# A graph layer on one core: the order of the first transfers, and what the engines do meanwhile

## The diff under test

The first round's indices are split on 32 partitions of 384 in place of 128 partitions of 96. The load of dst_row moves from ScalarE's queue to SyncE's, behind the broadcasts and h's stores, and w_row is asked for ahead of src_row. The first broadcast is cut in two, the fourth block by itself ahead of the other three; the second chunk's comes behind h's stores. An attribute load of the first round waits until its chunk's one-hot is made. On the engines, the three copies of turned tiles go from VectorE to ScalarE, what needs dst_row moves later, placing moves from the first chunk to the second, and TensorE's warm-up transposes are 4 and 6 where they were 2 and 2.

```diff
-    SHARE = EDGES_FIRST // P
+    SHARE = EDGES_FIRST // W            # tiles of the split: [W, SHARE], W = 32
...
-            def spread(i, j):
+            def spread(i, j, some=None):
+                blocks = some or quads(i, j)
+                loaded = extra_loaded if some and QUADS in some else lo_loaded[j]
...
-            spread(0, 0)
-            spread(0, 1)
+            spread(0, 0, range(QUADS, CBLOCKS))
+            spread(0, 0, range(QUADS))
             sp.wait_ge(h_ready, 1)
...
             sp.dma_start(last_nodes(h_dram), h_rows[WHOLE:LO_ROWS, 0:PART * H]).then_inc(h_stored, 16)
+            spread(0, 1)
+            load_rows(sp, dst_row, dst, dst_loaded)
...
-                    wait(sp, scattered[j], i)
+                    if first_round:
+                        sp.wait_ge(onehot_ready[j], 1)
+                    else:
+                        sp.wait_ge(scattered[j], i)
                     load_attr(sp, j, SKIP * GRP if is_last(i, j) else 0, TILES, edge_start(i, j), attr_loaded[j])
...
+            load_rows(act, w_row, weight.rearrange("e one -> (e one)"), weight_loaded)
             load_rows(act, src_row, src, src_loaded)
-            load_rows(act, dst_row, dst, dst_loaded)
-            load_rows(act, w_row, weight.rearrange("e one -> (e one)"), weight_loaded)
...
+            act.wait_ge(var_ready, 1)
+            nc.scalar.activation(stat[0:LO_ROWS, 3, :], stat[0:LO_ROWS, 2, :], ACT.Sqrt).then_inc(std_ready, 1)
             act.wait_ge(src_loaded, 48)
             nc.scalar.activation(srcf_row, src_row[:, ROW - BLOCK:ROW], ACT.Copy).then_inc(src_floats, 1)
-            act.wait_ge(var_ready, 1)
-            nc.scalar.activation(stat[0:LO_ROWS, 3, :], stat[0:LO_ROWS, 2, :], ACT.Sqrt).then_inc(std_ready, 1)
-            nc.scalar.activation(fifth, ...).then_inc(fifth_ready, 1)
+            act.wait_ge(first_tiles_turned, 3)
+            nc.scalar.copy(src_now ..., ids_turned).then_inc(first_ids, 1)          # were on VectorE
+            nc.scalar.copy(dst16[:, 0:R_FIRST, :] ..., tiles_turned).then_inc(first_tiles, 1)
+            nc.scalar.copy(w_now ..., weights_turned).then_inc(first_weights, 1)
...
+            nc.scalar.activation(fifth, ...).then_inc(fifth_ready, 1)               # behind src_t
+            def offset_dst():                                                       # dstf_row, was ahead of the loop
...
             def turn_weights():
+                act.wait_ge(first_ready, 1)
+                act.wait_ge(wcat_ready, 2)
...
                     weigh(0, 0)
+                    offset_dst()
+                    weigh(0, 1)
                     turn_dst()
-                    for j in range(1, AHEAD):
-                        weigh(0, j)
+                    weigh(0, 2)
...
+            def find_firsts():                                                      # less_first, was ahead of the table
+                dve.wait_ge(dst_loaded, 48)
...
             def make_first_one_hot():
-                dve.wait_ge(lo_loaded[0], 48)
+                dve.wait_ge(extra_loaded, 48)
...
                     for j in range(1, AHEAD):
                         find_hits(0, j)
+                    find_firsts()
...
                     if first_round and j == 0:
+                        split_ids()
+                    if first_round and j == 1:
                         place_blocks()
-                        split_ids()
-                    if j % PER == 0:
+                        find_places(i, 0, PER)
+                    if j % PER == 0 and not is_first(i, j):
                         find_places(i, j // PER, min(PER, n - j))
...
-            pe.wait_ge(src_floats, 1)
-            turn(srcf_row, 0, [src_turned], src_turns)
-            warm_up(2)
+            warm_up(4)
             pe.wait_ge(weight_loaded, 48)
             for c in range(HALVES):
                 turn(w_row, c, w_turned, w_turns)
-            warm_up(2)
+            pe.wait_ge(src_floats, 1)
+            turn(srcf_row, 0, [src_turned], src_turns)
+            warm_up(6)
...
-                    if first_round and j == 0:
+                    if first_round and j == 1:
                         turn_dst()
```

More of the change, by code:

```diff
@@ L133, in gnn_kernel @@
         one = sb("one", [1, 2], F32)
[L135 to L138, removed]
+        src_first = sb("src_first", [W, SHARE], I32)
+        part_first = sb("part_first", [W, 2, SHARE], F32)
+        lo16_first = sb("lo16_first", [W, SHARE], F16)
+        b16_first = sb("b16_first", [W, SHARE], F16)
         ids_first = sb("ids_first", [ROUND * GRP, P], I32)
@@ L230, in gnn_kernel @@
         less_start_ready, extra_onehot_ready = sem("less_start_ready"), sem("extra_onehot_ready")
+        extra_loaded = sem("extra_loaded")
         first_tiles, first_weights, first_ids = sem("first_tiles"), sem("first_weights"), sem("first_ids")
@@ L380, in stage_weights @@
                                  ].rearrange("p s t -> p (s t)")).then_inc(w_staged[u], 16)
-            def spread(i, j):
-                skipped = min(quads(i, j)) * BLOCK
-                end = (max(quads(i, j)) + 1) * BLOCK
+            def spread(i, j, some=None):
+                blocks = some or quads(i, j)
+                loaded = extra_loaded if some and QUADS in some else lo_loaded[j]
+                skipped = min(blocks) * BLOCK
+                end = (max(blocks) + 1) * BLOCK
                 first = i * (ROUND * CHUNK) + j * CHUNK + skipped
@@ L390, in spread @@
                                  lo_dram.rearrange("s e -> (s e)")[bass.ds(first, n)].rearrange(
-                                     "(o e) -> o e", o=1).to_broadcast([p1 - p0, n])).then_inc(lo_loaded[j], 16)
+                                     "(o e) -> o e", o=1).to_broadcast([p1 - p0, n])).then_inc(loaded, 16)
                 sp.dma_start(lo_bc[LO_ROWS:P, j, skipped:end],
                              b_dram.rearrange("s e -> (s e)")[bass.ds(first, n)].rearrange(
-                                 "(o e) -> o e", o=1).to_broadcast([P - LO_ROWS, n])).then_inc(lo_loaded[j], 16)
+                                 "(o e) -> o e", o=1).to_broadcast([P - LO_ROWS, n])).then_inc(loaded, 16)
             def first_edges(rows):
@@ L579, in _ @@
                                  ).then_inc(first_floats, 1)
+            act.wait_ge(var_ready, 1)
+            nc.scalar.activation(stat[0:LO_ROWS, 3, :], stat[0:LO_ROWS, 2, :], ACT.Sqrt).then_inc(std_ready, 1)
             act.wait_ge(src_loaded, 48)
             nc.scalar.activation(srcf_row, src_row[:, ROW - BLOCK:ROW], ACT.Copy).then_inc(src_floats, 1)
-            act.wait_ge(var_ready, 1)
-            nc.scalar.activation(stat[0:LO_ROWS, 3, :], stat[0:LO_ROWS, 2, :], ACT.Sqrt).then_inc(std_ready, 1)
-            nc.scalar.activation(fifth, src_row[:, :], ACT.Copy, scale=1.0 / BLK,
-                                 bias=-(BLK - 1) / (2.0 * BLK) - LO_OFF).then_inc(fifth_ready, 1)
+            act.wait_ge(first_tiles_turned, 3)
+            nc.scalar.copy(src_now[:, :, :].rearrange("p k g -> p (k g)"), ids_turned).then_inc(first_ids, 1)
+            nc.scalar.copy(dst16[:, 0:R_FIRST, :].rearrange("p s t -> p (s t)"), tiles_turned).then_inc(first_tiles, 1)
+            nc.scalar.copy(w_now[:, :, :].rearrange("p k t -> p (k t)"), weights_turned).then_inc(first_weights, 1)
             act.wait_ge(src_turns, 1)
@@ L589, in _ @@
                            ).then_inc(src_table_ready, 1)
[L590 to L594, removed]
+            nc.scalar.activation(fifth, src_row[:, :], ACT.Copy, scale=1.0 / BLK,
+                                 bias=-(BLK - 1) / (2.0 * BLK) - LO_OFF).then_inc(fifth_ready, 1)
+            def offset_dst():
+                act.wait_ge(dst_loaded, 48)
+                act.wait_ge(less_first_ready, 1)
+                for c in range(HALVES):
+                    nc.scalar.activation(dstf_row[:, c * BLOCK:(c + 1) * BLOCK], dst_row[:, c * BLOCK:(c + 1) * BLOCK],
+                                         ACT.Identity, bias=less_first[:, c, 0:1]).then_inc(dst_floats, 1)
             def turn_dst():
@@ L684, in _ @@
             nc.vector.tensor_scalar(stat[0:L, 2, :], stat[0:L, 0, :], 1.0 / H, EPS, ALU.mult, ALU.add).then_inc(var_ready, 1)
[L686 to L690, removed]
             dve.wait_ge(std_ready, 1)
@@ L696, in _ @@
             nc.vector.tensor_scalar(hs[0:L], sq[0:L], 0.0, SCALE, ALU.max, ALU.mult).then_inc(h_ready, 1)
[L697 to L700, removed]
             dve.wait_ge(h_ready, 1)
@@ L706, in _ @@
             nc.vector.tensor_tensor(lo, hs[0:L], hi, ALU.subtract).then_inc(parts_ready, 1)
+            def find_firsts():
+                dve.wait_ge(dst_loaded, 48)
+                firsts = dst_row[:, :].rearrange("s (c e) -> s c e", c=HALVES)[:, :, 0:1]
+                nc.vector.tensor_scalar(less_first[:, :, :], firsts.to_broadcast([NR, HALVES, W]), -1.0, None, ALU.mult
+                                        ).then_inc(less_first_ready, 1)
             def split_ids():
```

## The program it belongs to

```python
def layer(feat, review_feat, edge_w, src_idx, dst_idx, W_node, W_review):
    h = feat @ W_node.T                      # 3125 nodes x 16
    rf = review_feat @ W_review.T            # 103125 edges x 64 -> 16
    m = (h[src_idx] + rf) * edge_w
    return segment_sum(m, dst_idx, 3125)     # dst is sorted

h = maximum(layernorm(x), 0)                 # x: 3125 x 16
return x + layer(h, edge_attr_64, edge_weight1, src, dst, W_node, W_review)
```

## Where the time went without the edit

| what | value |
|---|---|
| time, median of 3 runs | 300.68 us (299.51 to 300.83) |
| the profiled execution's own time | 299.81 us |
| its span | 298.0 us |
| TensorE busy, whole span | 281.5 us (94%) |
| VectorE, ScalarE, GpSimd busy | 247.6, 221.7, 208.2 us |
| TensorE busy of the 100 us from 100 to 200 us | 99.89 us |
| TensorE busy of the 10 us from 40 to 50 us | 9.57 us |
| TensorE busy of the 5 us from 25 to 30 us | 2.96 us |
| transfers | 51.24 MB, mean 172 GB/s |

### One profiled run, no edit

The page is one execution under the profiler, slowest core; times in us unless marked ns, Lnnn a source line. Parts: engine busy times, 40 slices in busy tenths (PEclk is TensorE's granted clock), DMA queues, the critical chain, the costliest instruction groups (busy, mean ns, idle before and its releaser), DMA issues.

```text
span 298.0 us, 11800 instructions
## 1 busy us (share of the span) xinstructions
PE 281.5 (94%) x4424; PEld 266.2 (89%) x4424; DVE 247.6 (83%) x385; ACT 221.7 (74%) x885; POOL 208.2 (70%) x221
## 2 busy tenths in 40 slices
PE   4597999999999999999999999999999999999992
PEld 3486889999999999999999999999999999999982
DVE  5478889998898888889889888988988898897851
ACT  2556899988779679767966976796697779669650
POOL 7047777777777777777777777777777777777500
PEclk9679799999999999999999999999999999999996
DMA  6599989999898798889779879978988997872001
GB/s 179 163 233 208 221 208 216 197 208 197 174 211 188 153 198 197 171 172 214 167 168 200 198 152 179 225 169 166 202 182 169 169 223 168 179 166 43 8 4 32
DMA packets 127926, 51.24 MB, mean 172 GB/s; under 512 B 117012, under 2 KB 121020, under 8 KB 127906
## 3 DMA queue, kind: packets, MB, share of 16 engines
q1 hardware_dynamic: 120984, 47.87, 74.1%
q0 software_dynamic: 6400, 1.65, 4.9%
q10 hardware_dynamic: 522, 1.45, 1.6%
HBM read 49.67 MB, written 0.82 MB: 169 GB/s over the span
## 4 chain that ended last, share of the span: by engine, by line
PE 89%; DMA 4%; DVE 3%; issue 2%; SPq 0%; ACT 0%; DVEq 0%; ACTq 0%
PE picked L976 38%; PE picked L977 36%; PE block_sums L993 11%; PE acc L1007 4%; DMA b_dram<-b_first 2%; DVE V L778 1%; DMA lo_bc<-b_dram 1%; DMA src_first<-in_src_dram 1%; PE small L1047 1%; PE picked L1047 0%; DVE one_hot L754 0%; DVE placed L787 0%; DVE part_first L666 0%; DVE spare L710 0%; PE block_sums L911 0%
## 5 line engine op out<-in xcount | busy, mean ns | idle before, releaser
L531 POOL DMA_INDIRECT V<-h_dram,src_now x200 | 202.8, 1014 | 71.9 <-issue 60.0
L976 PE MATMUL picked<-h_hi,one_hot 128*128 128x208 f16 x1216 | 226.0, 255 | 5.5 <-DVE one_hot L762 2.8
L977 PE MATMUL picked<-h_lo,one_hot 128*128 128x208 f16 x1216 | 225.6, 255 | 0.0
L617 ACT ACTIVATE S<-hit,w_now 128x32 f32<-128x32 f16 x816 | 200.0, 338 | 3.8 <-DVE hit L770 3.8
L778 DVE TENSOR_REDUCE V<-picked 128x64 f32<-128x832 f32 x152 | 154.8, 1018 | 33.1 <-PE picked L977 25.5
L976 PEld LDWEIGHTS picked<-h_hi,one_hot 128*128 128x128 f16 x1216 | 119.9, 99 | 13.7 <-issue 4.8
L977 PEld LDWEIGHTS picked<-h_lo,one_hot 128*128 128x128 f16 x1216 | 120.0, 99 | 0.8
L754 DVE TENSOR_SCALAR one_hot<-lo_bc,lo_id 128x1536 f16<-128x1536 f16 (+1 forms) x102 | 63.0, 619 | 0.0
L627 ACT COPY sums<-block_sums 128x80 f32<-128x80 f32 (+1 forms) x51 | 11.5, 225 | 51.7 <-PE block_sums L993 50.7
L993 PE MATMUL block_sums<-V,S 128*32 128x80 f32 x1616 | 33.7, 234 | 0.1
L993 PEld LDWEIGHTS block_sums<-V,S 128*32 128x32 f32 x1616 | 28.8, 110 | 4.6 <-issue 4.5
(11 more groups left out here) (98 smaller groups left out, 47.4 us busy)
## 6 DMA issues: line engine op xcount, KB each, us to landing
V<-in_edge_attr_dram SPq DMA_DIRECT2D x50, 512.0 KB
lo_bc<-lo_dram SPq DMA_DIRECT2D x49, 336.0 KB
V<-h_dram,src_now POOLq DMA_INDIRECT x200
lo_bc<-lo_dram SPq DMA_DIRECT2D x49, 27.0 KB
lo_bc<-b_dram SPq DMA_DIRECT2D x49, 21.0 KB
lo_bc<-lo_dram SPq DMA_DIRECT2D x1, 448.0 KB
src_row<-in_src_dram ACTq DMA_DIRECT2D x1, 384.0 KB
dst_row<-in_dst_dram ACTq DMA_DIRECT2D x1, 384.0 KB
```

The source lines that it names most:

```text
L531: pool.indirect_dma_start(V[:, j, QUADS * GRP + g, F:G], None, h_dram, bass.IndirectOffsetOnAxis(src_now[:, j, g:g + 1], 0)).then_inc(rows ...
L617: last = nc.scalar.activation(S[:, j, t, :], hit[:, j, :, t], ACT.Copy, scale=w_now[:, j, t:t + 1])
L976: nc.tensor.matmul(picked(j, c)[:, g, :], edges, h_hi[:, k, :], start=(k == 0), stop=False)
L977: last = nc.tensor.matmul(picked(j, c)[:, g, :], edges, h_lo[:, k, :], start=False, stop=(k == PARTS - 1))
```

## On the chip

Change in run time: +1.2%.

The changed kernel takes 305.14 us (median of four runs, 303.04 to 308.75) against 300.49 us before. By the ratio, 1.0124 (95% interval 1.0078 to 1.0169), it is 1.2% slower, and it lies outside the range predicted.

A forecast was written before the change was run, and what follows sets the result against it. TensorE was taken to pace the kernel from about 40 us; 2.4 us (earlier first product) + 0.5 (clock) + 1.0 (maximum wait) - 0.7 (returned by placing) = 3.2 us, to 297.5 us, between 294.8 and 301.3 us.

The forecast's parts named there:

- The step that failed: From about 40 us on TensorE paces the kernel, so a microsecond won before the first product is one off the end.
- The strongest way to the other side: First round: held-back attributes idle transfers, second-round one-hots or scatters wait, late dst_row holds VectorE; 5 us, 302.5 us; slower: 0.15.
- The terms of the start: Serial path from indices to first one-hot: store, split and broadcast changes make the first product about 2.4 us earlier.
- The store of the block numbers: At the start, 5.18 us long: leaving dst_row's 408 KB out of the row loads beside it saves at most 2.4 us.
- the split: At the start, on 32 partitions: each operation takes four times as long; 1 us allowed against the change.
- the first broadcast: At the start: the first block's broadcast moves a quarter of the bytes, taking 1 us off 3.17 us.
- The clock: TensorE's granted clock, 0.58 at 15 to 20 us and 0.72 at 30 to 35 us: shorter idling may return 0.5 us.
- The wait for VectorE's maximum: TensorE's 2.0 us wait loses about 1 us as placing moves one chunk later; about 0.7 us returns there.

## Review

### Why the prediction was wrong

**The main cause.** The kernel became slower because its attribute loads of the first round wait for one-hots (the 0 and 1 tiles that VectorE makes from the broadcast indices). These loads hold up SyncE's queue; the source indices of the second round are asked for behind them, at 47.17 us in place of 39.96 us; and GpSimd, which gathers the rows of h for one block in four, stands 10.7 us before its gathers. It then gathers to the end with only its usual gaps of 0.3 us and never makes this up; the last scatter (the product that sums the edges of a block) waits for its rows and begins at 290.93 us in place of 287.17 us. With that wait taken out the changed kernel took 298.55 us, 0.8% less than before; that wait alone, put into the kernel before, made it 308.17 us, 2.2% more; and with the wait left in but the second round's indices asked for on another queue it took 299.83 us, no slower than before. The late dst_row added to the loss by the same way: used later, with the attribute loads' wait left in, the kernel took 301.85 us.

The length of GpSimd's own work is almost a constant. From its first gather to the start of its last it takes 261 to 263 us, plus what it waits for indices:

| kernel | first gather | waits for indices | last gather | the rest | time |
|---|---|---|---|---|---|
| before | 17.78 | 0.6 | 280.27 | 261.9 | 300.49 |
| changed | 14.88 | 11.0 | 287.66 | 261.8 | 305.14 |
| before, with the attribute loads' wait alone | 18.41 | 10.9 | 291.48 | 262.2 | 308.17 |
| changed, without that wait | 14.89 | 5.6 | 281.34 | 260.9 | 298.55 |
| changed, dst_row first used later | 15.14 | 7.0 | 285.34 | 263.2 | 301.85 |
| changed, indices on ScalarE's queue | 14.86 | 6.2 | 283.30 | 262.2 | 299.83 |
| changed, without that wait, dst_row used later | 15.08 | 4.8 | 281.91 | 262.0 | 298.87 |

(all in us, gathers by their start; the rest is the last gather less the first gather and the waits. The times are from three sets of runs, in which the kernel before took 300.49, 301.07 and 300.97 us.)

**The step that failed** is the first: that TensorE paces the kernel from 40 us on, so that a microsecond won at the start is one off the end. TensorE was indeed almost never idle, but GpSimd ran beside it with little slack: in the kernel before, its last gather began at 280.27 us, rows took some 3.0 us to land in the changed kernel, and the scatter that takes them began at 287.17 us, which leaves an estimated 3.9 us. Its 70% of busy time hid that:

```profile
L531 POOL DMA_INDIRECT V<-h_dram,src_now x200 | 202.8, 1014 | 71.9 <-issue 60.0
```

Of its 71.9 idle us, 60.0 us stood in the 0.3 us gaps that the profile puts down to issue and 11.2 us before its first gather, so from there on it had next to nothing to give. In place of TensorE's pace, the runs showed GpSimd's last gather setting the end once its indices came late: 7.4 us later, it moved the end by 3.76 us.

**The strongest way to the other side** was that held-back attributes leave the transfers idle, so that one-hots or scatters of the second round wait, and that a late dst_row holds VectorE; it was given 302.5 us, and a slower kernel a chance of 0.15. The edits that cost time were named rightly, but not what carried the cost. The transfers did slow down (146 GB/s from 25 to 30 us against 211 before), but no scatter waits for attributes in the trace; what came late were 4 KB of indices, by their place in a queue.

**The terms of the start** held. The first product was to be 2.4 us earlier and is 2.9 us earlier; the first one-hot is made 3.0 us earlier. Before and after:

```profile
14.73 0.62 DVE L762 TENSOR_SCALAR one_hot<-lo_bc,lo_id 128x512 f16<-128x512 f16 x2 [2.20 <-DMA lo_bc<-b_dram]
15.49 0.33 PE L976 MATMUL picked<-h_hi,one_hot 128*128 128x208 f16 x1 [2.81 <-DVE one_hot L762]
...
11.74 0.62 DVE L775 TENSOR_SCALAR one_hot<-lo_bc,lo_id 128x512 f16<-128x512 f16 x2 [0.61 <-DMA lo_bc<-b_dram]
12.62 0.38 PE L992 MATMUL picked<-h_hi,one_hot 128*128 128x208 f16 x1
```

The store of the block numbers shrank by 2.2 us, from 5.18 to 2.96 us, where 2.4 us was put down to one row load fewer beside it. That this is the reason is not shown: the same store also went from 128 to 32 partitions, and no run separates the two. From the split's first operation to the start of that store it took 2.56 us on 32 partitions (3.33 to 5.89 us) against 1.99 us on 128 (3.59 to 5.58 us): 0.6 us more, where 1 us was allowed. From the last request of the first broadcast to the one-hot it took 2.1 us (9.61 to 11.74 us) in place of 3.2 us (11.53 to 14.73 us), as the 1 us taken off there said.

**The clock** was to give 0.5 us back. The granted clock rose from 0.58 to 1.00 at 15 to 20 us and from 0.72 to 1.00 at 30 to 35 us, but fell from 1.00 to 0.66 at 20 to 25 us, after TensorE had stood 3.1 us behind VectorE. What this was worth in time no run shows.

**The wait for VectorE's maximum** was to lose 1 us of its 2.0 us. Placing did leave the first chunk, but the late dst_row made a new wait of 3.1 us in the same place; with dst_row used later it was 0.4 us. Even so, a step that VectorE does once at the end of the first round, the last joining of the reach flags, came at 53.10 us in place of 55.47 us: 2.4 of the 3.2 us predicted were there. Without the attribute loads' wait it came at 52.59 us, 2.9 us earlier than before, and that kernel is 0.79% or 2.4 us shorter: there most of what is won at the start does reach the end.

### What to carry to other kernels

A busy share does not tell an engine's slack. For each engine that works to the end, add its busy time and the gaps that it always has, and see how long before the end its last result is ready; that margin is what a late start may cost for nothing. A wait put into a queue that goes in program order delays all that stands behind it, so list what does, small transfers above all, before a load is held back, or ask for those on another queue.

### What the runs showed that was not expected

- A wait of TensorE was followed by a low clock in one place and not in others. In the changed kernel the scatter that waited 1.72 us for gathered rows (it began at 67.24 us) is followed by products 0.17 us apart until 71.5 us, and 0.09 us apart from then on; the granted clock was 0.90 from 60 to 70 us, where the kernel before shows 1.00. With dst_row used later, scatters waited 1.64 us (beginning at 63.78 us) and 1.41 us (at 75.81 us), and the products behind both stayed 0.09 us apart, with a clock of 1.00. Early in the kernel it is the same: a 3.1 us wait for VectorE was followed by a clock of 0.66 at 20 to 25 us, and one of 3.0 us in the same place, with the indices on ScalarE's queue, by 1.00. What makes the difference is not shown.
- Once GpSimd set the end here, what the other engines gained did not show: without the attribute loads' wait, using dst_row later brought the first round's end forward by 2.1 us (50.48 in place of 52.59 us), and the time was 298.87 against 298.55 us.
- Four times the elements on a quarter of the partitions did not take four times as long: the four operations of the split took 2.5 us (3.33 to 5.86 us) in place of 1.6 us (3.59 to 5.14 us). A single one's length is no guide: the second took 0.38 us before, 0.43 us in the changed kernel and 1.18 us in the one without the attribute loads' wait.
